# Scaling the turned rows on VectorE instead of ScalarE in the first batch's routed stage

### What is the reference?

```python
# x: (2, 1024, 128) f32
h = layernorm(x) * (1 + ca) + sa
scores = q @ k.T * scale                        # sparse head
kth = top_k(scores, int(1024 * 0.1))[0][..., -1:]
probs = softmax(where(scores >= kth, scores, -1e9))
x = x + ga * attention(h)
h = layernorm(x) * (1 + cb) + sb                # per batch, per feature
g = silu(flat @ w1_e);  u = flat @ w3_e         # 8 experts, 128 -> 512
out_e = (g * u) @ w2_e                          # 512 -> 128
routed = sum_e gates[:, e] * out_e              # top 2 of 8
x = x + gb * (0.5 * shared + 0.5 * routed)
```

### Which lines change?

The scale and shift of the turned rows, one multiply-add per tile with a scale and a shift for each partition, is issued on VectorE for the first batch. There it stands behind the product of the tile two ahead of it in order, and ahead of the search's instructions. The second batch keeps it on ScalarE.

```diff
 @@ scalar: def routed(b, search=None)
-                for j in range(2):
-                    turn_in(b, j)
+                if not search:
+                    for j in range(2):
+                        turn_in(b, j)
...
-                    if j + 2 < RT:
+                    if j + 2 < RT and not search:
                         turn_in(b, j + 2)
 @@ vector
+            def turn_in(b, j):
+                n = RT * b + j
+                dve.wait_ge(q["r_xt"], n + 1)
+                dve.tensor_scalar(h_r[:, n % 4, :], bank_of(5 + n % 2)[:, 0:P], mcol[:, 3, b:b + 1], mcol[:, 2, b:b + 1],
+                                  ALU.mult, ALU.add).then_inc(q["r_h"], 1)
...
             def routed(b, search=False, combined=None):
+                if search:
+                    for j in range(2):
+                        turn_in(b, j)
                 for j in range(RT + 2):
                     group, at = divmod(j, 3)
                     if j < RT:
                         product_rows(b, j)
+                    if search and j + 2 < RT:
+                        turn_in(b, j + 2)
                     if search:
                         n = NT + group
```

### What did one profiled run look like?

One profiled execution on the slowest core, in us unless ns is written; L12 is line 12 of the kernel. 1 busy time (PEld: TensorE's weight loads), 2 busy tenths in 40 slices (PEclk: granted clock), 3 DMA queues, 4 the chain that ended last, 5 costly groups with the idle time before them and its releaser, 6 DMA issues. The chain is left out here.

```text
span 479.4 us, 7440 instructions
## 1 busy us (share of the span) xinstructions
PE 384.3 (80%) x2270; PEld 252.4 (53%) x2270; DVE 301.7 (63%) x854; ACT 272.3 (57%) x492; POOL 114.6 (24%) x156
## 2 busy tenths in 40 slices
PE   0849989888886796885899999866768889999970
PEld 0627634444444574554465555555644566677750
DVE  2464489999999657684667777764566912453224
ACT  2114478888888556543577888844855115555430
POOL 5330011000000000004345554230000145666330
PEclk9999999999999569599979999995887989999995
DMA  9980000000000000100101112000000131122104
GB/s 182 321 246 0 2 0 0 2 1 1 3 0 1 1 1 1 45 1 22 29 23 40 33 34 36 16 23 6 1 21 23 53 71 38 51 65 56 28 23 137
DMA packets 21862, 19.61 MB, mean 41 GB/s; under 512 B 6124, under 2 KB 17124, under 8 KB 21828
## 3 DMA queue, kind: packets, MB, share of 16 engines
q1 hardware_dynamic: 17472, 12.41, 9.0%
q0 software_dynamic: 3216, 6.21, 5.4%
q10 hardware_dynamic: 1140, 0.57, 0.5%
HBM read 14.06 MB, written 5.11 MB: 40 GB/s over the span
## 5 line engine op out<-in xcount | busy, mean ns | idle before, releaser
L1168 PE MATMUL pb<-w,et 128*128 x184 | 91.4, 622 | 1.2 <-ACT et L613 1.2
L393 POOL DMA_INDIRECT et<-rows_scratch,rows_from x46 | 45.5, 989 | 187.2 <-DVE rows_to L1051 139.2
L506 ACT ACTIVATE early<-s_all,kguess 128x1024 bf16<-128x1024 f32 x56 | 64.5, 1152 | 20.7 <-DVE kguess L810 12.0
L1096 DVE TENSOR_TENSOR el<-silu,pb 128x512 f32<-128x512 f32 x46 | 31.4, 682 | 68.5 <-ACT silu L621 68.5
L1168 PEld LDWEIGHTS pb<-w,el 128*128 128x128 f32 x368 | 47.4, 195 | 40.4 <-issue 40.4
L1168 PE MATMUL pb<-qk,qs 128*128 128x512 f32 x128 | 59.5, 600 | 3.1 <-ACT el L473 2.1
L1168 PE MATMUL pb<-w,el 128*128 x368 | 51.9, 285 | 12.4 <-ACT el L626 8.1
L400 POOL DMA_INDIRECT y_scratch<-et,rows_to x46 | 45.2, 982 | 53.0 <-DVE et L1104 46.9
L1267 PE MATMUL pb<-ident,el 128*128 128x128 f32 x256 | 39.6, 305 | 15.2 <-DVE el L928 9.8
L1267 PEld LDWEIGHTS pb<-ident,el 128*128 128x128 f32 x256 | 32.4, 156 | 29.6 <-issue 15.6
L1168 PEld LDWEIGHTS pb<-w,et 128*128 128x128 f32 x184 | 32.4, 196 | 27.1 <-issue 25.8
(11 more groups left out here) (235 smaller groups left out, 650.2 us busy)
## 6 DMA issues: line engine op xcount, KB each, us to landing
w<-in_L_ffn_w_e_dram SPq DMA_DIRECT2D x2, 2048.0 KB, 11.2
x_sb<-y_scratch SPq DMA_DIRECT2D x16, 128.0 KB, 2.4
x_sb<-in_L_attn_x_dram SPq DMA_DIRECT2D x2, 512.0 KB, 6.2
rows_scratch<-x_sb SPq DMA_DIRECT2D x4, 256.0 KB, 2.3
out_dram<-x SPq DMA_DIRECT2D x8, 128.0 KB, 1.9
et<-rows_scratch,rows_from POOLq DMA_INDIRECT x46, 2.6
y_scratch<-et,rows_to POOLq DMA_INDIRECT x46, 2.3
silu<-in_L_ffn_w_s_dram SPq DMA_DIRECT2D x2, 256.0 KB, 4.4
```

The source lines that it names most:

```text
L393: pool.indirect_dma_start(out=rows_in[:, n % 4, :], out_offset=None, in_=rows_d[b], in_offset=bass.IndirectOffsetOnAxis(ap=rows_from[:, b, ...
L506: act.activation(under[:, t % 2, :] if r == 3 and t < NT else ajunk, s_all[:, t, :], ACT.Sign, scale=-1.0, bias=col(kguess, t * 4 + r), ac ...
L1096: dve.tensor_tensor(gu_r[:, n % 2, :], silu[:, j % 3, :], bank_of(2 + n % 2), ALU.mult).then_inc(q["r_gu"], 1)
L1168: return pe.matmul(out, lhsT, rhs, start=start, stop=stop)
```

### How fast was the old version?

| what | value |
|---|---|
| time, median of 3 runs | 482.2 us (481.43 to 482.63) |
| profiled execution | 481.1 us, span 479.4 us |
| PE busy | 384.3 us, 80% |
| DVE busy | 301.7 us, 63% |
| ACT busy | 272.3 us, 57% |
| L613, the scaling on ScalarE, both batches | 46 instructions, 20.6 us |
| first batch's routed stage | from about 226 us to 325 us |

### What was predicted before the run?

A VectorE-ScalarE loop was taken to bound the first routed stage; +0.37 us per group over six to seven groups gives +2.2 to +2.6 us, less some 0.2 at the start: 484.4 us expected, range 482.3 to 486.3 us.

### What happened to the run time?

The kernel now needs 0.55% more time.

The changed kernel takes 485.0 us (484.58 to 485.36, 4 runs) against 482.31 us before (481.43 to 482.63, 4 runs): a ratio of 1.0055 with a 95% interval of 1.0033 to 1.0076, or 2.7 us more (1.6 to 3.7 us). The profiled execution took 484.58 us, with a span of 482.8 us.

The account below looks back on a forecast made before the run.

Parts of the forecast that it names:

- What bounds the stage: First routed stage: a loop through VectorE and ScalarE, one turn per three tiles, sets the time, with TensorE a little behind.
- The rival that the forecast named: VectorE's stretch has hidden slack, so ScalarE's relief of 0.23 to 0.35 us per group wins: about 480.2 us; faster 0.12.
- What ScalarE gives back: One scaling per group lies on ScalarE's part, delaying the copy 0.35 us; the next guess limits the gain to about 0.23 us.
- All three scalings lie on VectorE's part: All three scalings of a group fall on VectorE's unbroken stretch in the first routed stage, adding 0.60 us per group.
- one scaling on VectorE: Each moved scaling was priced at 0.20 us of VectorE's chain, from the output tile's scaling of the same shape.
- the net per group: In the routed stage's loop, VectorE's addition less ScalarE's gain was to lengthen each group of three tiles by 0.37 us.
- The early groups: First group or two of the stage, TensorE's granted clock 0.79: the addition hides or gains a little, some 0.2 us.
- the forecast sum: Six to seven groups of the routed stage give +2.2 to +2.6 us, less some 0.2 us at the start.

### Why was the prediction right, and which term was mis-sized?

The main cause: the first batch's routed stage runs in a serial loop of VectorE and ScalarE, one turn per three tiles, and the change puts 3 x 0.32 us on VectorE's part of it and takes only about 0.24 us from ScalarE's. The turn goes from 11.48 to 12.18 us in the traces, and the kernel from 482.3 to 485.0 us (+2.7 us, interval 1.6 to 3.7 us). Forecast were 484.4 us and slower.

- **What bounds the stage: right.** The forecast was a loop in which VectorE works on through three products of 128x512 and the search's sorting, then ScalarE counts, scales, copies, counts again and takes the silu while VectorE waits. In the traces VectorE's part grew by 0.94 us and ScalarE's shrank by 0.25 us, which is the 0.70 us of the period within the rounding. It was also shown by parts. With the third scaling of each group simply left out, the period was 11.24 us, so ScalarE's part is no slack. The rival that the forecast named, slack in VectorE's stretch and 480.2 us, is ruled out: the 0.96 us of scalings put on that stretch came out as 0.94 us.
- **What ScalarE gives back: right, with its size.** Only one of three scalings stands on ScalarE's part of the loop, and of its 0.35 us only 0.23 us was to come back, because the next count also waits for a guess from VectorE. With that scaling left out the loop lost 0.24 us. After the change the copy starts 0.57 us ahead of the next count (265.00 to 265.57), where it was 0.46 us before (265.07 to 265.53): ScalarE now waits for the guess.
- **All three scalings lie on VectorE's part: right.** With only the third moved the period was 11.56 us (+0.08 us), with only the first two moved 12.11 us (+0.63 us). An equal share for each would have been 11.71 and 11.95 us.
- **The term that was mis-sized: one scaling on VectorE.** It was taken as 0.20 us, from the scaling of the output tile with the same shape and a PSUM source. It measured 0.32 us. The output scaling reads a second tensor; the new one reads two values per partition, the scale and the shift. With constants in their place the same instruction held VectorE for 0.20 us and the period was 11.82 us. So the net per group is +0.70 us, not the forecast +0.37 us. The trace before had the price: a scaling of 128x128 with two values per partition 340 ns, with one 284 ns. The Trainium skill, page "Vector Engine (DVE) Microarchitecture Reference", section "Measured stream behaviour on trn2", gives about 75 ns for each instruction and 1.0417 ns for each column after overlap, which is an estimate of 208 ns for 128 columns. The constants' 0.20 us agrees with it; the 0.32 us with two values per partition does not.
- **The early groups: missed.** The forecast was that in the first one or two groups, where TensorE's granted clock was 0.79, the addition would hide. The first group paid in full, 11.31 to 12.02 us. The 0.79 was a mean over 24 us: from 230 to 238 us, in the first group, the clock was at its full level, and it was low ahead of the group and from its last 2 us on. The loop by itself asks for about 4.8 us over the stage; the forecast sum had about 2.2 us.
- **Why the time still came out near the forecast: in part luck.** The price of a scaling and the early groups both made the sum too small, by 2.6 us together, and the timed difference is smaller than the loop's. Some of that is seen in the first pair of traces. In the second group the kernel before lost 2.28 us over its period while TensorE's granted clock was 0.71 over 8 us, the changed kernel only 0.25 us at 0.88, and so that pair shows +2.79 us in the stage. In a second pair the losses were 0.96 and 0.47 us, and the stage showed +4.38 us. Without this loss the stage took 89.97 and 89.92 us in the two traces before and 94.79 us in both after. So the change costs 4.8 us in the loop, and the close agreement of 484.4 and 485.0 us is not the merit of the sum.

What stays open: the timed +2.7 us (1.6 to 3.7 us) lies below the loop's 4.8 us, and the timed differences of the other kernels do not always follow their loops either. Where the third scaling was left out 3.75 us were gained and 1.7 us by the loop; with constants 0.1 us was lost and 2.4 us by the loop; where the first two were moved it was 3.7 and 4.4 us, and where the third alone was 0.7 and 0.6 us. In the traces each kernel's stage, less what its second group lost, lies within 0.1 us of the loop's sum, so the gaps lie outside the loop. The second group's loss was 0 to 2.3 us. The rest of the span took 387.2 to 391.4 us over all the kernels, and 387.2 and 390.4 us in the two traces of the kernel before. The clock has a part in that as well: the product of one tile with its two 128x512 weights took 1.98 us there in one of these two and 3.67 us in the other. How both average over the timed executions, and whether the instruction order shifts the averages, was not shown.

### What carries over to other kernels?

Before an instruction is moved to an engine that looks free by its share, find the loop that sets the period of the stage, and mark which part of it each engine holds: the same work can be free in one slot and cost its full length in the next, and a saving ends where the next wait takes over. Price the instruction from a row with the same operation and the same kinds of operands, not only the same shape: two per-partition values made it 0.32 us instead of 0.20 us. When the total is compared with the loop's sum, look for stretches at another granted clock in both traces, outside the changed stage too, and take a second trace of each before a part of the difference is put down to the change.

### What did the runs show of the hardware that was not expected?

- On VectorE each operand read as one value per partition added 56 to 60 ns to a multiply-add or its like, alike for 1 and for 128 columns and for sources in SBUF and PSUM: 150 ns without and 207 ns with one (128x1), 284 ns with one and 340 ns with two (128x128, SBUF), 284 ns with two constants and 404 ns with two such operands (128x128, PSUM). The instruction behind it started 0.12 us later for two of them.
- TensorE's clock fell to 1.2 GHz near the end of the stage's first group, during or just behind a wait of TensorE (2.74 and 2.67 us in the two traces of the kernel before, 3.29 and 3.31 us in those of the changed one). In the kernel with the third scaling left out, where the wait was 2.32 us and the clock had been low until about 232.3 us, it stayed at 2.4 GHz there; which of the two made the difference is not shown. How much work lay in the slow stretch differed between executions of one program: the same product of a tile with its two 128x512 weights took 3.46 us in one trace of the kernel before and 2.25 us in the other. The Trainium skill, page "TensorE: Matmul & The Clock Gate", section "Part 1: The HAM clock gate", says that the number of matmuls at the low clock at a kernel's start varies from run to run of one kernel; these two traces show the like in mid-kernel.
